# Queries and keys projected once per batch and put into head-group rows by 0/1 selection matmuls, in an attention and mixture-of-experts kernel

## The chip, the cores and the metric

The kernel runs on all 8 NeuronCores of one Trainium2 chip. Each core computes 2 of the 16 batches and holds all the weights; nothing is exchanged between cores. The metric is the device time of one launch in microseconds (us) of the slowest core. TensorE is written PE (its weight loads PEld), VectorE DVE, ScalarE ACT, GpSimd POOL, and SyncE, which issues nearly all DMAs, SP.

## What is computed

Per batch, with x of 512 tokens by 128 channels, 16 heads of 8 channels and 8 experts of 256 hidden units:

```
q = x @ Wq.T + bq ; k = x @ Wk.T + bk ; v = x @ Wv.T + bv     # (B, T, 16 heads, 8)
scores = einsum('bqhd,bkhd->bhqk', q, k) * attn_scale ; masked in chunks of 64
out = softmax(scores) @ v ; x = layernorm(x + out @ Wo.T + bo)
probs = softmax(x @ Wg) ; the best 2 of 8 experts, their shares normalised
y = sum over experts of share * (relu(x @ W1[e] + b1[e]) @ W2[e] + b2[e])
x = layernorm(x + y)
```

The host reverses the order of the 64-token chunks, which makes the mask an ordinary causal one. A head has only 8 channels. To keep fp32 accuracy with the faster fp32r matmuls, each head takes 32 partition rows: three copies of its 8 channels (high part, low part and high part again, in such an order for queries and for keys that the product over the rows is high x high + high x low + low x high), two rows that carry the negated row maximum (keys hold ones there), and 6 empty rows. Four heads make a group of 128 rows. There are 4 groups per batch, 8 in all.

## The kernel before, in words

**Stacking queries and keys.** For each group the kernel makes stacked keys and stacked queries: 16 "parts", numbered n = 2 x group for keys and 2 x group + 1 for queries. The weights come from the host already stacked: 128 columns per part, with every head's 8 columns three times (`wqk`, made at L1221). `project_qk(n, half)` (L616) multiplies them with xT in plain fp32, in two halves of 256 tokens. `high_qk(n)` (L860, ACT) then writes the rounded value, scaled by a 0/1 column so that only the low-part rows get it; `stack_qk(n)` subtracts it from the projection plus bias, which leaves the high part in some rows and the low part in others. `stack_qk` runs on DVE (L1026), and on POOL (L544) for parts 2 to 5; ACT copies those out of PSUM first (L880). `place_keys` (L460, SP) copies each head's 32 key rows by DMA into its own 128-row tile, which is otherwise zero; heads 0 and 1 are copied by ACT (L991).

**The attention pipeline.** All engines follow a plan of slots: `put(slot, stage, ...)` in `plan()` (L97) appends a stage to a slot, and every engine walks the slots in order and executes its own stages. A slot is one third of a head. In slots 0 to 95 PE computes `score_unit` (L665, from `q_full`), ACT the exponential (L902), POOL the causal zeroing (L534), PE the values (L682). The row maxima run 13 to 15 slots ahead: PE `max_unit` (L639, from `q_base`), DVE a fused add and max (L1040). In slots -13 to -1 only the maxima of the first group run. When a group's 12 maxima are done, DVE writes them as two parts (`neg_max`, L1051), PE adds them to the queries (`max_rows`, L653), ACT copies the sum to `q_full` (`put_rows`, L895), and the group's first score can start.

**Where the parts are projected.** Parts 0 to 5 are projected around the start, the first six halves ahead of slot -13 and one half in each slot after it. Parts 6 and 7 take slots -1, -1, 8 and 11; later ones slots first, first + 1, first + 8 and first + 11, where first = 12 x group is the group's first slot. The expert stage of batch 0 and all that follows attention in batch 1 run after slot 96.

**Start-up.** SP loads `wqk` group 0, xT of batch 0, `packed` (biases, scale and small constants), `wqk` groups 1 to 3, `wvo`. POOL builds the identity and clears buffers (L513 to L532). DVE makes the scaled biases (L1015 to L1018), ACT scales the query weights (L855). `load_w2` is at slot -9 of SP's plan; `load_w1` (slot 2) issues x_tok and xT of batch 1 as well. `place_keys(3)` is at slot 3, behind it.

**Elsewhere.** `split_high` (ACT) and `split_low` (POOL) cut the expert weights into parts, 8 pieces at slots 8 to 52; `residual_in(0)` (POOL) is at slot 9.

## Time and profile before

| | |
|---|---|
| time, median of 3 runs | 202.39 us (201.91 to 202.53) |
| the profiled execution's own time | 201.04 us |
| span of its slowest core (core 5) | 199.3 us |
| spans of the 8 cores | 187.3 to 199.3 us |
| PE busy in the span | 172.0 us (86%) |
| DVE busy | 142.8 us (72%) |
| ACT busy | 122.3 us (61%) |
| POOL busy | 86.3 us (43%) |
| granted clock of PE, mean on core 5 | 0.948 |

The profile is of one execution, on its slowest core; the median is of other executions of the same program. A busy share averages stages with different bounds, so the stages have to be read one by one. The granted clock is the share of full speed (2.4 GHz) that PE was given; 0.5 is the lower level, 1.2 GHz.

### The profile page before, as it was taken

How to read it: one execution, taken by the hardware profiler on the slowest of the kernel's cores; microseconds unless marked ns; L12 is line 12 of the kernel's file. 1: busy time of each engine (PE TensorE's matmuls, PEld its weight loads, DVE VectorE, ACT ScalarE, POOL GpSimd, SP SyncE). 2: the span in 40 equal slices, each digit the busy share in tenths (PEclk: the TensorE clock that was granted, in tenths of full speed). 3: DMA queues.
4: the chain of work that ended last, by engine and by line, in shares of the span. 5: the costliest groups of instructions: out<-in, count | busy, mean ns of one | idle time of the engine just before them, and what ended most of it. 6: DMA issues, size and time to landing. Idle time of an engine off the chain costs nothing.

```text
span 199.3 us, 3350 instructions; the slowest of 8 cores (187.3 to 199.3 us)
## 1 busy us (share of the span) xinstructions
PE 172.0 (86%) x1051; PEld 116.3 (58%) x1051; DVE 142.8 (72%) x453; ACT 122.3 (61%) x233; POOL 86.3 (43%) x119
## 2 busy tenths in 40 slices
PE   4879975999999999999997999779679947999860
PEld 2758754667585766857544455537456833678630
DVE  3579799878789887788981040798987319799952
ACT  6296574868596785836656376635755609359711
POOL 8818036534566443231524122365705506358622
PEclk9999999999999999999997599999999995599996
DMA  4412797020200102000000004920000194001001
GB/s 81 133 26 66 168 273 235 2 54 3 53 0 18 39 0 56 0 3 0 2 0 5 0 0 90 264 74 0 0 0 0 38 206 186 0 0 54 0 3 54
DMA packets 6098, 10.89 MB, mean 55 GB/s; under 512 B 1008, under 2 KB 2288, under 8 KB 5824
## 3 DMA queue, kind: packets, MB, share of 16 engines
q1 hardware_dynamic: 6080, 10.67, 20.8%
q8 instruction: 9, 0.15, 0.3%
q14 instruction: 9, 0.07, 0.1%
HBM read 8.14 MB, written 0.56 MB: 44 GB/s over the span
## 4 chain that ended last, share of the span: by engine, by line
PE 55%; DVE 11%; issue 10%; DMA 7%; ACT 6%; POOL 5%; POOLq 1%; ACTq 0%; DVEq 0%
PE ps L678 12%; PE ps L696 11%; PE ps L648 9%; DMA sbc<-shares 6%; PE ps L626 6%; POOL k_head L592 4%; PE ps L782 4%; PE ps L797 3%; DVE ps L1047 3%; DVE hs L1162 2%; PE ps L662 2%; DMA shares<-scT 2%; PE ps L660 1%; ACT k_head L961 1%; PE ps L755 1%
## 5 line engine op out<-in xcount | busy, mean ns | idle before, releaser
L1047 DVE CUSTOM_DVE_ANT_0 ps<-ps,neg 128x512 f32<-128x512 f32 (+3 forms) x128 | 60.5, 512 | 13.4 <-PE ps L648 12.9
L910 ACT ACTIVATE probs<-ps 128x512 f32<-128x512 f32 (+1 forms) x96 | 49.0, 527 | 20.4 <-PE ps L678 20.1
L541 POOL TENSOR_SCALAR_AFFINE_SELECT probs<-probs 128x128 f32<-128x128 f32 x64 | 24.7, 406 | 63.3 <-ACT probs L910 63.3
L678 PE MATMUL ps<-q_full,k_head 128*128 128x512 f32 (+3 forms) x128 | 43.7, 386 | 1.1 <-ACT probs L910 0.6
L592 POOL TENSOR_TENSOR k_head<-hs,k_head 128x512 fp32r<-128x512 f32 x19 | 29.8, 1580 | 29.8 <-ACT k_head L961 29.7
L1162 DVE TENSOR_TENSOR hs<-hs,sbc 128x512 f32<-128x512 f32 x32 | 29.1, 943 | 17.1 <-DMA sbc<-shares 16.2
L648 PE MATMUL ps<-k_head,q_base 128*128 128x512 f32 (+3 forms) x128 | 37.1, 333 | 2.1 <-ACT k_head L991 1.2
L678 PEld LDWEIGHTS ps<-q_full,k_head 128*128 128x128 f32 x128 | 23.2, 194 | 19.9 <-ACT probs L910 10.2
L951 ACT ACTIVATE hs<-ps,packed 128x512 f32<-128x512 f32 x32 | 21.9, 686 | 10.5 <-PE ps L782 10.5
L797 PE MATMUL ps<-k_head,w2h 128*128 128x512 f32 x64 | 26.4, 422 | 2.0 <-DVE k_head L1155 1.0
L961 ACT ACTIVATE k_head<-hs 128x512 fp32r<-128x512 f32 x32 | 19.8, 626 | 13.0 <-DVE hs L1162 12.9
L696 PE MATMUL ps<-probs,v_aug 128*32 128x256 f32 (+2 forms) x384 | 27.3, 365 | 0.4 <-POOL probs L541 0.4
L648 PEld LDWEIGHTS ps<-k_head,q_base 128*128 128x128 f32 x128 | 21.9, 189 | 4.6 <-DVE q_base L1036 1.9
L626 PE MATMUL ps<-xT,wqk 128*128 128x256 f32 x64 | 21.1, 436 | 1.9 <-DMA xT<-xT_in 1.9
L1047 DVE DVE_READ_ACCUMULATOR2_ANT smax<- 128x1 f32 x128 | 18.0, 141 | 0.0
L797 PEld LDWEIGHTS ps<-k_head,w2h 128*128 128x128 f32 x64 | 12.5, 196 | 8.2 <-issue 3.5
L782 PE MATMUL ps<-y1h,w1h 128*128 128x512 f32 x32 | 14.0, 436 | 3.8 <-ACT hs L951 3.8
L626 PEld LDWEIGHTS ps<-xT,wqk 128*128 128x128 f32 x64 | 12.3, 215 | 4.1 <-DMA xT<-xT_in 2.7
L696 PEld LDWEIGHTS ps<-probs,v_aug 128*32 128x32 f32 x384 | 8.1, 109 | 10.9 <-issue 6.2
L782 PE MATMUL ps<-y1h,w1l 128*128 128x512 f32 x32 | 13.1, 410 | 0.0
L797 PE MATMUL ps<-k_head,w2l 128*128 128x512 f32 x32 | 13.1, 410 | 0.0
L782 PE MATMUL ps<-y1l,w1h 128*128 128x512 f32 x32 | 13.1, 409 | 0.0
(116 smaller groups left out, 218.5 us busy)
## 6 DMA issues: line engine op xcount, KB each, us to landing
sbc<-shares SPq DMA_DIRECT2D x16, 256.0 KB, 7.4
sbc<-w_in SPq DMA_DIRECT2D x2, 1024.0 KB, 9.3
k_head<-high SPq DMA_DIRECT2D x30, 64.0 KB, 2.0
wqk<-wqk_in SPq DMA_DIRECT2D x4, 128.0 KB, 4.6
xT<-xT_in SPq DMA_DIRECT2D x2, 256.0 KB, 6.0
x_tok<-x_tok_in SPq DMA_DIRECT2D x2, 256.0 KB, 9.6
out<-o_tok SPq DMA_DIRECT2D x4, 128.0 KB, 1.9
packed<-packed_in SPq DMA_DIRECT2D x1, 146.0 KB, 4.8
```

The source lines that it names most:

```text
L541: G.affine_select(out=v, in_=v, compare_op=ALU.is_ge, fill=0.0, base=0, pattern=pattern, channel_multiplier=-1).then_inc(causal, 1)
L592: G.tensor_tensor(hs_l[:, U % HB, :], hs[:, U % SB, :], hs_h[:, U % HB, :].bitcast(F32), ALU.subtract).then_inc(hs_l_done, 1)
L626: mm = nc.tensor.matmul(qk_bank(n)[1][:, at], wqk[:, g, w, :], xT[:, b, at], start=True, stop=True)
L648: mm = nc.tensor.matmul(max_bank(n)[1][:, at:at + P * (i + 1)], q_base[:, (NG * b + g) % 3, P * i:P * i + P], k_head[:, h, 0:P * (i + 1)], ...
L678: mm = nc.tensor.matmul(ST[n % 2][:, at:at + T - P * i], k_head[:, GH * g + j, P * i:P * i + P], q_full[:, (NG * b + g) % 2, P * i:T], sta ...
L696: mm = nc.tensor.matmul(PV[32 * j:32 * j + 32, q:end], v_aug[:, i, head_of(g, j), :], probs[:, n % 2, j, at:at + end - q], start=(piece == ...
L782: mm = nc.tensor.matmul(hidden_bank(U)[1], w[:, at:at + P], y[:, b, :], start=(k == 0), stop=(k == 2))
L797: mm = nc.tensor.matmul(y_bank(b)[1], w[:, C * u:C * u + C], h[:, U % HB, :], start=False, stop=(k == 2 and u == HU - 1))
L910: A(probs[:, gg % 2, j, at:at + width], ST[n % 2][:, 0:width], ACT.Exp).then_inc(exp_done, 1)
L951: A(hs[:, U % SB, :], hidden_bank(U)[1], ACT.Relu, bias=b1).then_inc(relu_done, 1)
L1047: ins = V.tensor_tensor_reduce(scores, scores, neg[:, T - P * (i + 1):T], 1.0, MASKED, ALU.add, ALU.max, smax[:, GH * g + j, i:i + 1])
L1162: V.tensor_tensor(hs[:, U % SB, :], hs[:, U % SB, :], sbc[:, u // 2, :], ALU.mult).then_inc(hs_done, 1)
```

## The change

The host's arrays stay as they are. Out of the stacked weights the kernel now copies each head's 8 columns once, which gives an ordinary 128-column weight for queries (ACT, scaled) and one for keys (DVE). `project_qk(b, w)` runs once per batch and side, on all 512 tokens. `high_qk(b, w)` (ACT) and `low_qk(b, w)` (DVE) split the result into two fp32r tiles (`y1h` and `y1l`, which are free until the first layer norm). `select(n)` is then two fp32r matmuls of 512 columns per part, with 0/1 matrices (`picks`, kept in `w1l` until the experts need it), that put every head's high and low channels into its rows. `stack_qk(n)` becomes a copy out of PSUM on ACT; parts 1, 3 and 5 are copied by DVE (`stack_queries`). POOL stacks nothing.

At the start POOL clears `w1l` (128 x 2048) ahead of its other clears. DVE writes the picks in six strided copies of the identity and sums two small tables from it, ahead of everything it does with loaded data. The per-channel biases come by four small DMAs from ACT's queue. SP loads the whole of `wqk` in one DMA ahead of xT and `packed`. Batch 1 is projected in slots 9 (keys) and 10 (queries). `split_low` of w1's pieces moves to slots 59, 61, 63 and 65 and waits for the last select. `place_keys(3)` moves to slot 1, ahead of `load_w1`.

```diff
-            for part, slots in ((0, (first, first + 1) if gg else (-1, -1)), (1, (first + 8, first + 11))):
-                for half in range(2):
-                    put(slots[half], "project_qk", 2 * n + part, half)
-                put(max(slots[1], 1), "high_qk", 2 * n + part)
-                put(max(slots[1], 1) + 2, "stack_qk", 2 * n + part)
+            for part, slot in ((0, first if gg else -1), (1, first + 8)):
+                put(slot, "select", 2 * n + part)
+                put(max(slot + 1, 1), "stack_qk", 2 * n + part)
                 if part == 0:
-                    put(max(slots[1], 1) + 2, "place_keys", n)
+                    put(max(slot + 1, 1), "place_keys", n)
...
+    for w, slot in ((1, 9), (0, 10)):
+        put(slot, "project_qk", 1, w)
+        put(slot, "high_qk", 1, w)
+        put(slot, "low_qk", 1, w)
+    for n in range(SELECTED_FIRST, 2 * STARTUP_GROUPS):
+        put(SLOT_FIRST + n - SELECTED_FIRST, "select", n)
+        if stacked_on_vector(n):
+            put(SLOT_FIRST + n - SELECTED_FIRST, "stack_queries", n)
...
-            sp.dma_start(wqk[:, 0], wqk_in[0]).then_inc(wqk_loaded[0], 16)
+            sp.dma_start(wqk[:, :, :, :], wqk_in.rearrange("g p w m -> p g w m")).then_inc(wqk_loaded, 16)
             sp.dma_start(xT[:, 0, :], xT_in[0]).then_inc(xT_loaded[0], 16)
             sp.dma_start(packed[:, :], packed_in).then_inc(packed_loaded, 16)
-            for g in range(1, NG):
-                sp.dma_start(wqk[:, g], wqk_in[g]).then_inc(wqk_loaded[g], 16)
...
+            G.memset(w1l[:, :].bitcast(F32), 0.0).then_inc(picks_zeroed, 1)
...
+            def project_qk(b, w):
+                pe.wait_ge(xT_loaded[b], 16)
+                pe.wait_ge((wq_scaled_done, wk_copied)[w], 1)
+                take(qk_bank(b, w)[0], lowered_qk(b, w))
+                nc.tensor.matmul(qk_bank(b, w)[1], wqk_own[:, w, :], xT[:, b, :], start=True, stop=True).then_inc(qk_done, 1)
+
+            def select(n):
                 b, g, w = n // (2 * NG), n // 2 % NG, 1 - n % 2
+                pe.wait_ge(*lowered_qk(b, w))
+                if n < 2:
+                    pe.wait_ge(picks_set, SPLIT * (n + 1))
+                take(stack_bank(n)[0], stacked(n))
+                for k, part in enumerate((qk_high, qk_low)):
+                    mm = nc.tensor.matmul(stack_bank(n)[1], picks[:, w, k, g, :], part[:, w, :], start=(k == 0), stop=(k == 1))
+                mm.then_inc(select_done, 1)
...
+            dve.wait_ge(ident_set, 1)
+            dve.wait_ge(picks_zeroed, 1)
+            for w in (1, 0):
+                for s in range(SPLIT):
+                    to = picks[:, w, int(s == 2 - w)].rearrange("p g (j r) -> p g j r", r=ROWS)[:, :, :, D * s:D * s + D]
+                    V.tensor_copy(to, ident.rearrange("p (g j d) -> p g j d", g=NG, d=D)).then_inc(picks_set, 1)
...
             dve.wait_ge(packed_loaded, 16)
+            dve.wait_ge(wqk_loaded, 16)
+            V.tensor_copy(own_weights(1), own_columns(1)).then_inc(wk_copied, 1)
+            dve.wait_ge(bias_loaded, 16 * NG)
+            own = bias_in.rearrange("p (w g) -> p w g", w=2)
+            link(V.tensor_tensor(own, own, group_of[:, :].unsqueeze(1).broadcast_to([P, 2, NG]), ALU.mult))
+            link(V.tensor_reduce(bias[:, :], own, AX.X, ALU.add))
+            V.tensor_scalar(bias[:, 0:1], bias[:, 0:1], packed[:, SCALE:SCALE + 1], None, ALU.mult).then_inc(bias_set, 1)
...
+            high_qk(0, 1)
+            high_qk(0, 0)
+            stack_qk(0)
```

## Rows read from the trace of the kernel before

**Rows 1.** Page: shares of the span in the chain that ended last.

```profile
PE 55%; DVE 11%; issue 10%; DMA 7%; ACT 6%; POOL 5%; POOLq 1%; ACTq 0%; DVEq 0%
```

**Rows 2.** Cores: span and mean granted clock.

```profile
core 1: 198.8 us, clock 0.956
core 2: 187.3 us, clock 0.995
core 5: 199.3 us, clock 0.948
```

**Rows 3.** One stretch, core 5: length, then busy us per engine, granted clock, DMA.

```profile
40.00:60.00 20.00, 20.00 (x155) 13.61 (x154) 15.85 (x62) 15.06 (x30) 9.99 (x18) 1.00 0.12 27
```

**Rows 4.** Chain that ended last, core 5: start us, length us, engine, tensor, line, instructions.

```profile
26.16 0.61 DVE high L1036
...
34.07 0.43 PE ps L626 x2
...
57.04 0.40 PE ps L662 x4
...
68.88 0.39 PE ps L662 x4
...
79.40 0.89 PE ps L635 x8
81.57 0.40 PE ps L662 x4
...
176.03 0.70 PE ps L797 x3
```

**Rows 5.** Timeline, first score of slot 12: start, length, engine, line, operation, idle before.

```profile
34.47 0.19 PEld L678 LDWEIGHTS ps<-q_full,k_head 128*128 128x128 f32 x1 [0.37 <-ACT q_full L900]
```

**Rows 6.** Timeline of the start-up, core 5.

```profile
2.18 1.37 SPq L448 DMA_DIRECT2D wqk<-wqk_in  x3
...
5.54 5.49 PE L626 MATMUL ps<-xT,wqk 128*128 128x256 f32 x12 [1.94 <-DMA xT<-xT_in]
6.49 0.40 ACT L855 ACTIVATE wqk<-wqk,packed 128x128 f32<-128x128 f32 x1 [2.21 <-DMA packed<-packed_in]
...
6.91 1.99 DVE L1018 TENSOR_SCALAR bias_lo<-bias,packed 128x4 f32<-128x4 f32 x2
...
7.05 1.80 POOL L531 MEMSET k_head<- 128x2048 f32 x1
...
9.82 1.42 ACT L881 ACTIVATE high<-ps,bias_lo,packed 128x512 fp32r<-128x512 f32 x2
10.61 0.75 DVE L1036 SCALAR_TENSOR_TENSOR high<-ps,bias,high 128x512 fp32r<-128x512 f32 x1 [1.17 <-ACT high L881]
...
11.44 1.28 ACT L991 ACTIVATE k_head<-high 32x512 fp32r<-32x512 f32 x2 [0.20 <-issue]
...
12.22 0.47 PE L648 MATMUL ps<-k_head,q_base 128*128 128x512 f32 x1 [1.19 <-ACT k_head L991]
...
20.32 0.18 DVE L1062 TENSOR_SCALAR nmax<-smax 128x16 fp32r<-128x16 f32 x1
...
21.72 0.60 ACT L900 ACTIVATE q_full<-ps 128x512 fp32r<-128x512 f32 x1 [3.52 <-PE ps L662]
```

**Rows 7.** DMA view of 0 to 12 us, core 5: GB/s in 40 equal slices.

```profile
GB/s 0 0 0 0 0 0 126 222 89 48 212 169 85 12 0 191 279 164 178 231 304 359 341 304 181 65 0 0 0 0 0 0 0 0 0 0 0 0 0 0
```

**Rows 8.** Core 0, one stretch of the start-up, columns as in rows 3.

```profile
12.00:14.00 2.00, 1.79 (x5) 1.54 (x6) 0.78 (x3) 1.95 (x4) 0.00 (x0) 0.54 0.29 66
```

**Rows 9.** Core 0, timeline: its first `put_rows`.

```profile
23.31 0.60 ACT L900 ACTIVATE q_full<-ps 128x512 fp32r<-128x512 f32 x1 [3.87 <-PE ps L662]
```

**Rows 10.** Timeline, core 5, around slot 10.

```profile
30.30 1.32 DVE L1062 TENSOR_SCALAR nmax<-smax 128x16 fp32r<-128x16 f32 x1
...
32.89 0.50 PE L660 MATMUL ps<-q_base,ident_r 128*128 128x512 f32 x1 [2.01 <-DVE nmax L1063]
```

**Rows 11.** Page: DMA issues, count, KB each, us to landing.

```profile
xT<-xT_in SPq DMA_DIRECT2D x2, 256.0 KB, 6.0
```

More of the change, by code:

```diff
@@ L86 @@
 ZERO_STEPS = (2, 1, 1, GH)
-PROJECTED_FIRST = 6
+SELECTED_FIRST = 2
 WARM_UPS = 4
@@ L138, in plan @@
         put(8 + 6 * i, "split_high", i)
-        put(10 + 6 * i, "split_low", i)
+        put(10 + 6 * i if i < W_PIECES // 2 else 59 + 2 * i - W_PIECES, "split_low", i)
     put(9, "residual_in", 0)
@@ L230, in moe_attention_kernel @@
         x_tok = sb("x_tok", [P, B, NT, C])
-        high = sb("high", [P, 3, T], F32R)
+        keys = sb("keys", [P, 2, T], F32R)
         q_base = sb("q_base", [P, 3, T], F32R)
@@ L275, in moe_attention_kernel @@
         y1 = out_sb = o_tok
-        base = [probs[:, 1, n, 0:T] for n in range(2)]
         hs_h, hs_l = k_head[:, 0:HB, :], k_head[:, HB:2 * HB, :]
-        KEYS, QUERIES = (0, 1), 2
+        qk_high, qk_low = y1h, y1l
+        picks = w1l.rearrange("p (w k g m) -> p w k g m", w=2, k=2, g=NG)
         ps = ctx.enter_context(nc.psum_tensor("ps", [P, 8, T], F32))
@@ L288, in moe_attention_kernel @@
         packed_loaded = sem("packed_loaded")
-        wqk_loaded = [sem(f"wqk_loaded{g}") for g in range(NG)]
+        wqk_loaded = sem("wqk_loaded")
+        bias_loaded = sem("bias_loaded")
+        wk_copied = sem("wk_copied")
         wvo_loaded = sem("wvo_loaded")
@@ L542, in causal_head @@
                                     pattern=pattern, channel_multiplier=-1).then_inc(causal, 1)
-            def stack_qk(n):
-                gg, w = n // 2, 1 - n % 2
-                pool.wait_ge(high_done, n + 1)
-                pool.wait_ge(base_done, sum(stacked_on_pool(m) for m in range(n + 1)))
-                low = high[:, KEYS[gg % len(KEYS)] if w else QUERIES, :]
-                G.tensor_tensor(low if w else q_base[:, gg % 3, :], base[n % 2], low.bitcast(F32),
-                                ALU.subtract).then_inc(stack_pool_done, 1)
             def residual_in(b):
@@ L593, in low_hidden @@
                                 ALU.subtract).then_inc(hs_l_done, 1)
-            for n in range(2 * STARTUP_GROUPS):
-                if stacked_on_pool(n):
-                    stack_qk(n)
             stages = {"residual_in": residual_in, "first_scaled": first_scaled, "split_low": split_low,
@@ L668, in score_unit @@
                 if n == 0:
-                    for m in range(2, 4):
+                    for m in (0, 2):
                         pe.wait_ge(*stacked(m))
@@ L828, in _ @@
                 keep_warm(Y)
-            startup = [(n, half) for n in range(2 * STARTUP_GROUPS) for half in range(2)]
-            for n, half in startup[:PROJECTED_FIRST]:
-                project_qk(n, half)
+            for w in (1, 0):
+                project_qk(0, w)
+            for n in range(SELECTED_FIRST):
+                select(n)
             for slot in range(SLOT_FIRST, SLOT_END):
@@ new lines, in _, with high_qk @@
+            act.wait_ge(wqk_loaded, 16)
+            act.wait_ge(packed_loaded, 16)
+            A(own_weights(0), own_columns(0), ACT.Identity, scale=packed[:, SCALE:SCALE + 1]).then_inc(wq_scaled_done, 1)
+            act.wait_ge(bias_set, 1)
+            def high_qk(b, w):
+                act.wait_ge(qk_done, 2 * b + 2 - w)
+                if b:
+                    act.wait_ge(select_done, 2 * NG - w)
+                A(qk_high[:, w, :], qk_bank(b, w)[1], ACT.Identity, bias=bias[:, w:w + 1]).then_inc(high_done, 1)
@@ new lines, in stack_qk @@
+            def stack_qk(n):
+                if stacked_on_vector(n):
+                    return
+                gg, w = n // 2, 1 - n % 2
+                act.wait_ge(select_done, n + 1)
+                if w:
+                    if gg >= 2:
+                        for j in range(GH):
+                            act.wait_ge(keys_in[GH * ((gg - 2) % NG) + j], 16 * ((gg - 2) // NG + 1))
+                    A(keys[:, gg % 2, :], stack_bank(n)[1], ACT.Identity, bias=ones_rows[:, :]).then_inc(stack_done, 1)
+                else:
+                    if gg >= 3:
+                        act.wait_ge(sm_done, UNITS * GH * (gg - 2))
+                        act.wait_ge(mr_done, gg - 2)
+                    A(q_base[:, gg % 3, :], stack_bank(n)[1], ACT.Identity).then_inc(stack_done, 1)
```

141 lines of the change are left out of this document (59 added, 82 removed).

## The prediction, made before the changed kernel was run

> **What bounds the kernel now.** I read the cores first: 187.3 to 199.3 us, with mean granted clocks from 0.995 to 0.948 [rows 2]. So part of the slowest core's time is stretches at the lower clock, which fall differently on each core. Next the chain of waits: over half of it is PE [rows 1]. That is an average, so I go by stage. From 40 to 60 us PE is busy all 20.00 us, DVE 15.85, ACT 15.06 [rows 3]. The chain shows that PE's work adds up there: the last matmuls of `max_rows` stand at 57.04 and 68.88, 11.84 us apart, and at 81.57, 12.69 later; the second interval holds the value projection of batch 1, 0.89 us [rows 4]. Work taken from PE in these groups comes back in full, except where PE is waiting. It waits at the start of each group: at slot 12 PE idles 0.37 us for `q_full`, although half a projection was put into slot 11 to fill that hole [rows 5].
>
> Before slot 0 it is otherwise. The first maximum starts at 12.22 us, the first `neg_max` at 20.32, the first `put_rows` at 21.72 [rows 6]. Between 12.7 and 20.3 DVE does the twelve units back to back; this stretch goes at DVE's pace. Slots 0 to 9 still do: the chain runs over DVE there, a key stacking of 0.61 us among it [rows 4]. What stands ahead of 12.22 us is a serial chain: loads, biases, rounded value, subtraction, key copy, matmul.
>
> **The change in the groups.** Half a projection is 0.43 us in the chain. An fp32r matmul of 512 columns is 0.70 / 3 = 0.23 us [rows 4], so a `select` of two is 0.43 to 0.47: no cheaper than one half. The gain is in second halves that disappear. Those of slots first + 1 of groups 1 to 4 are on PE's path: 4 x 0.43 = -1.7 us. Those of first + 11 (and of slot 11) fill the hole that ends with `q_full` [rows 5]: 0, at most 5 x 0.3 = 1.5 if the copy to `q_full` moved earlier too. Stacking moves from DVE to ACT, which each have 4 to 5 us free in 20 [rows 3]: 0.
>
> Batch 1's projections are new in slots 9 and 10, 2 x 0.43 = 0.86 us each. The first costs its 0.86. The second is queued behind `max_rows` and sits in the hole, which took one half and 0.37 us of idleness, 0.8 in all; but it waits for the keys' bank, which ACT (0.71) and DVE (0.75) must read first. I take +0.6, between 0 and 1.2. Together +1.5, from 0.9 to 2.1.
>
> xT of batch 1 must be there by slot 9. Before, SP issued it ahead of `place_keys(3)`, now behind it, so behind the ACT copy of slot 1 and four key DMAs of about 0.46 us each (the issue rate of 1.37 / 3) [rows 6]. From slot 0 on: 1.5 us to that copy, 1.8 for the four, 1.0 for x_tok and xT, and 6.0 to landing [rows 11] make 10.3 us, against some 9 slots of 0.87 = 7.8. With the 1 MB of w2 landed by then the 6.0 should shrink to about 4: a stall of 0.4, from 0 to 2.5.
>
> In one place a stall could go. `neg_max` of group 1, two tiny DVE operations, begins at 30.30 and its first takes 1.32 us instead of the 0.18 of the one at 20.32 [rows 10, 6], and PE idles 2.01 us behind it. `residual_in` and `split_low` run on POOL just then. The times of loads and slots shift against each other, so I cannot say whether they meet again: 0 or -2.0, taken as -1.0. Taking `stack_qk(6)` off DVE's paced stretch gives -0.7.
>
> **The change in the start-up.** (a) Loads. The keys' weights need all 512 KB of `wqk`, then xT, then `packed`, 914 KB. The slices of 0.3 us add up to that at about 7.0 us [rows 7]; with completion 7.3, against 6.49 for `packed` before [rows 6]. (b) DVE. Its bias operations of four elements, begun at 6.91, took 1.99 us and ended as POOL's clear of 128 x 2048 (7.05, 1.80 long) did [rows 6]: they do not run beside it. The new clear of `w1l` has the same size, so every later clear comes 1.8 us later: one now runs from 6.84 to 8.64, the next from 8.85 to 10.65. The copy of the key weights, ready at 7.3, gets through at 8.8 (7.8 if the picks' copies have pushed POOL back and it slips between two clears, 10.7 if the picks' six copies were themselves held up). (c) PE. The six first halves took 5.49 us, 0.92 each, twice the later 0.43 [rows 6, 4]: PE ran at the lower level, and now it has idled from 3.6 to 8.8. Keys are projected by 8.8 + 1.83 = 10.6, queries by 12.5.
>
> By the Trainium skill, "SBUF — State Buffer", section "SBUF: two separate sides", DVE's two-port copies and any GpSimd instruction take one port pair by an exclusive lock for the whole instruction. The 1.99 us beside the 1.80 us clear agree. By that rule all six copies of the identity are exposed to the clears as well, which is the third case below.
>
> By "TensorE: Matmul & The Clock Gate", section "Part 1: The HAM clock gate", the throttled clock is the default and activity releases it. The 0.92 us halves behind the idle gap agree; by full-speed halves instead the queries would be ready 1.9 us sooner.
>
> (d) The chain from there: the queries' rounded value 0.71 to 13.2; subtraction 0.75 to 14.0; `select(1)` 0.5 to 14.5; the DVE copy of 512 columns, not in the trace, between ACT's 0.60 and DVE's two-input 0.75, taken as 0.7, to 15.2; first maximum at 15.3 [rows 6]. The key side (rounding at 10.7, subtraction to 12.2, `select(0)`, ACT copy and one of the two 0.64 us placements of rows 6) is done at 14.7, not last. So +3.1 us, from +2.1 to +5.0 by (b). (e) Two more DVE copies, of parts 3 and 5, stand in the stretch that goes at DVE's pace: 2 x 0.7 = +1.4 (1.2 to 1.5); POOL did those beside it. (f) Clock. Core 0 had 0.54 from 12 to 14 us and reached `put_rows` at 23.31 instead of 21.72 [rows 8, 9, 6]: 1.6 us. With PE idler this now hits most cores; the slowest core did not have it before: +0.8, from 0 to 1.6.
>
> The other removals (POOL's stackings, ACT's double copies) and the added bias DMAs end before the loads or stand beside DVE's stretch: 0. Moving w1's `split_low` to slots 59 to 65 leaves 20 slots to its first use: 0.
>
> **Sum.** 3.1 + 1.4 + 0.8 (start) - 0.7 - 1.7 + 1.5 + 0.4 - 1.0 (groups) = +3.8 us. Against the profiled execution's own 201.04 (span 199.3 and 1.7 around it) that is 204.8; this execution was 1.35 under the median of 202.39, so the median comes to 206.2.
>
> **The rivals.**
> - *The copies of the picks meet the clears.* DVE gets in only between two POOL instructions, the weight copy comes through at 10.7 and the first maximum at 17.2. Against it: three small DVE operations got through between two clears. 206.2 + 1.9, with the whole clock loss 0.8 more: 208.9.
> - *PE's relief reaches the end.* Place: slots -1 to 59, in which 20 halves (8.6 us) become 10 selects and two projections (6.0). If all 2.6 us pay, the second projection standing in its hole, the `neg_max` stall goes (-2.0), DVE's stacking pays 0.7 and the start costs 2.1 + 1.2: 2.6 + 2.0 + 0.7 against 3.3 gives -2.0, 200.4 us. It decides once the start-up costs less than about 5 us in total with the stall gone. For it: PE is full in these slots [rows 3]. Against it: the idle 0.37 at each group's start.
> - *xT of batch 1 comes late.* With the old 6.0 us landing, 10.3 - 7.8 = 2.5 us of stall at slot 9 instead of 0.4: 208.3. Against it: w2 has landed.
> - *The trade is even*: the stall gone and the clock loss absent, 206.2 - 1.0 - 0.8 and xT in time, with the low end of (b) and (e), 206.2 - 1.0 - 0.8 - 0.4 - 1.2 = 202.8.
>
> **Chances.** Forecast 0.48, own range 204 to 208; picks held up 0.18; xT late 0.10; relief reaches the end 0.16; even trade 0.08. About 0.3% (0.6 us) is what a measurement of this kernel can tell from no change. Faster 0.17, same 0.08, slower 0.75. The low and the high ends of all terms reach about 201 and 213; the range that holds 8 in 10 is 201.4 to 209.6.
>
> **What would show it.** First `max_unit` at 15.3 us (14.3 would say that the weight copy slipped in, 17 that the picks were held up). From there to `neg_max` 8.1 + 1.4 us. First `put_rows` at 27. The row intervals of groups 2 to 4 0.4 us shorter than 11.84, not 1.2. PE idle ahead of the first score of each group for longer than 0.37. A `neg_max` at slot 8 of 0.2 us or again of 1.3. The forecast is wrong if the first score starts before 24 us, or if the groups lose more than 1 us each.

## The result, and the profile after

The changed kernel takes 206.63 us, the median of 4 runs (205.04 to 207.91). The kernel before took 202.15 beside it (201.87 to 202.53). The ratio is 1.0185, with a 95% interval of 1.0136 to 1.0235. So it is slower, by 4.5 us at the medians; whether by more than 2% the interval leaves open. 206.2 was forecast. Ratios here are of executions in the faster of the two states that the cores can run in, medians and ranges of all executions. The sum's total held. Its start-up part held on the mean of the cores (+5.2 us), and its part for the groups had the wrong sign. The profiled execution took 207.91 us.

The page of the changed kernel, first the shares in the chain that ended last, then two groups of instructions (engine, operation, tensors, count | busy us, mean ns | idle before them and what ended it):

```profile
PE 54%; DMA 11%; issue 9%; ACT 9%; DVE 8%; POOL 4%; SPq 2%; POOLq 1%; ACTq 0%; DVEq 0%
...
L702 PE MATMUL ps<-q_full,k_head 128*128 128x512 f32 (+3 forms) x128 | 42.0, 372 | 4.2 <-ACT q_full L928 3.2
...
L641 PE MATMUL ps<-xT,wqk_own 128*128 128x512 f32 x8 | 6.8, 970 | 7.6 <-DVE wqk_own L1053 5.4
```

DMA has gone from 7 to 11% of the chain and DVE from 11 to 8% [rows 1]: the end now hangs more on loads and less on DVE. The projections' matmuls waited 7.6 us. 5.4 of them ended with the copy of the key weights; most of these went by before its data had landed. The scores waited 3.2 us for `q_full`.

Cores of the changed kernel, span and mean granted clock:

```profile
core 0: 206.1 us, clock 0.950
...
core 3: 206.2 us, clock 0.959
...
core 5: 205.6 us, clock 0.960
...
core 7: 196.2 us, clock 0.988
```

Before, 187.3 to 199.3 [rows 2]. The slowest core of before and of after are unlike each other, so I set them side by side by stage. A stage ends with a `put_rows` (ACT's copy to `q_full`).

| stage | before, core 5 | after, core 3 | difference |
|---|---|---|---|
| start to first `put_rows` | 21.72 | 28.63 | +6.9 |
| first interval | 12.10 | 14.13 | +2.0 |
| second | 11.82 | 12.86 | +1.0 |
| third, fourth | 11.84, 11.83 | 11.93, 11.50 | -0.2 |
| fifth to seventh | 12.70, 12.63, 11.11 | 12.67, 12.67, 11.12 | 0.0 |
| from there to the end | 93.6 | 90.7 | -2.9 |

The last line is not the change's work. On two cores with few clock falls that stretch takes 82.8 us in the kernel before (core 2) and 82.8 in a kernel with the change (core 4 of `e2_kept_warm`). Behind 50 us the granted clock falls short of 1.00 by 10.3 us in sum on core 5 before and by 6.8 on core 3 after. So the profiled span rose by 6.9 us where start and groups alone lost 9.7.

The start-up, timeline of core 3 of the changed kernel (start us, length us, engine, line, operation, count, idle before it and what ended that):

```profile
3.40 2.76 DVE L1047 CAST w1l<-ident 128x128 fp32r<-128x128 f32 x6 [0.20 <-POOL w1l L544]
...
4.14 1.87 POOL L550 MEMSET k_head<- 128x2048 f32 x1
...
6.99 1.80 POOL L553 MEMSET v_aug<- 128x2048 f32 x1
7.47 1.39 DVE L1053 COPY wqk_own<-wqk 128x128 f32<-128x128 f32 x1 [1.07 <-issue]
...
9.01 3.75 PE L641 MATMUL ps<-xT,wqk_own 128*128 128x512 f32 x4 [5.42 <-DVE wqk_own L1053]
...
11.16 0.69 ACT L891 ACTIVATE y1h<-ps,bias 128x512 fp32r<-128x512 f32 x1 [3.25 <-PE ps L641]
...
15.59 0.69 DVE L1077 CAST q_base<-ps 128x512 fp32r<-128x512 f32 x1 [1.31 <-PE ps L651]
...
16.34 0.80 PE L672 MATMUL ps<-k_head,q_base 128*128 128x512 f32 x1 [0.78 <-DVE q_base L1077]
...
20.24 0.63 PE L672 MATMUL ps<-k_head,q_base 128*128 128x512 f32 x1
...
22.55 0.40 PE L672 MATMUL ps<-k_head,q_base 128*128 128x512 f32 x1
...
27.23 0.18 DVE L1101 TENSOR_SCALAR nmax<-smax 128x16 fp32r<-128x16 f32 x1
...
28.63 0.60 ACT L928 ACTIVATE q_full<-ps 128x512 fp32r<-128x512 f32 x1 [7.46 <-PE ps L686]
...
36.58 0.18 DVE L1101 TENSOR_SCALAR nmax<-smax 128x16 fp32r<-128x16 f32 x1
```

The copy of 128 x 128 took 1.39 us and came through at 8.86, as POOL's clear of `v_aug` ended at 8.79. PE stood idle until then. Its four matmuls (two for keys, two for queries in the records) took 3.75 us. Rounding (L891) starts at 11.16 where it started at 9.82 [rows 6], and the second rounding at 12.80. The first maximum is at 16.34, and the stretch at DVE's pace ends at 27.23 instead of 20.32. The same matmul of the maxima takes 0.63 us at 20.24 and 0.40 at 22.55: on this core PE leaves the lower level only at 21.9, where the first record of its granted clock begins. The `nmax` operation at slot 8 takes 0.18, on all eight cores; before, it was 1.31 or 1.32 on four cores, core 5 among them [rows 10].

### The profile page after: what moved, and what is told of

Same layout as the page of the kernel before. It is cut to its first block, busy times and chain, and to the rows that moved or that the text cites. A ratio compares the mean times of both kernels' runs of the same rounds, so it can differ in the third digit from the quotient of the medians.

```text
span 206.2 us, 3281 instructions; the slowest of 8 cores (196.2 to 206.2 us)
## 1 busy us (share of the span) xinstructions
PE 172.2 (83%) x1029; PEld 113.8 (55%) x1029; DVE 142.7 (69%) x456; ACT 118.1 (57%) x227; POOL 83.1 (40%) x116
## 4 chain that ended last, share of the span: by engine, by line
PE 54%; DMA 11%; issue 9%; ACT 9%; DVE 8%; POOL 4%; SPq 2%; POOLq 1%; ACTq 0%; DVEq 0%
PE ps L702 12%; PE ps L720 10%; PE ps L672 8%; DMA sbc<-shares 5%; PE ps L806 5%; PE ps L651 4%; PE ps L821 4%; POOL k_head L615 4%; PE ps L641 3%; DMA packed<-packed_in 2%; DMA xT<-xT_in 2%; ACT q_full L928 2%; DVE hs L1201 2%; DMA shares<-scT 1%; ACT probs L938 1%
## 5 line engine op out<-in xcount | busy, mean ns | idle before, releaser
L938 ACT ACTIVATE probs<-ps 128x512 f32<-128x512 f32 (+1 forms) x96 | 49.7, 531 | 23.1 <-PE ps L702 22.7
L702 PE MATMUL ps<-q_full,k_head 128*128 128x512 f32 (+3 forms) x128 | 42.0, 372 | 4.2 <-ACT q_full L928 3.2
L1201 DVE TENSOR_TENSOR hs<-hs,sbc 128x512 f32<-128x512 f32 x32 | 29.2, 944 | 16.5 <-DMA sbc<-shares 15.3
L702 PEld LDWEIGHTS ps<-q_full,k_head 128*128 128x128 f32 x128 | 22.8, 190 | 23.1 <-ACT probs L938 12.0
L989 ACT ACTIVATE k_head<-hs 128x512 fp32r<-128x512 f32 x32 | 19.8, 628 | 12.5 <-DVE hs L1201 12.4
L720 PE MATMUL ps<-probs,v_aug 128*32 128x256 f32 (+2 forms) x384 | 26.4, 355 | 0.4 <-POOL probs L570 0.4
L672 PEld LDWEIGHTS ps<-k_head,q_base 128*128 128x128 f32 x128 | 23.0, 199 | 5.1 <-DVE q_base L1077 1.5
L821 PEld LDWEIGHTS ps<-k_head,w2h 128*128 128x128 f32 x64 | 12.5, 196 | 8.3 <-issue 3.7
L641 PE MATMUL ps<-xT,wqk_own 128*128 128x512 f32 x8 | 6.8, 970 | 7.6 <-DVE wqk_own L1053 5.4
L1194 DVE TENSOR_TENSOR k_head<-hs,k_head 128x512 fp32r<-128x512 f32 x13 | 10.9, 836 | 0.1
```

What stands on the lines that cost most here:

```text
L672: mm = nc.tensor.matmul(max_bank(n)[1][:, at:at + P * (i + 1)], q_base[:, (NG * b + g) % 3, P * i:P * i + P], k_head[:, h, 0:P * (i + 1)], ...
L702: mm = nc.tensor.matmul(ST[n % 2][:, at:at + T - P * i], k_head[:, GH * g + j, P * i:P * i + P], q_full[:, (NG * b + g) % 2, P * i:T], sta ...
L720: mm = nc.tensor.matmul(PV[32 * j:32 * j + 32, q:end], v_aug[:, i, head_of(g, j), :], probs[:, n % 2, j, at:at + end - q], start=(piece == ...
L821: mm = nc.tensor.matmul(y_bank(b)[1], w[:, C * u:C * u + C], h[:, U % HB, :], start=False, stop=(k == 2 and u == HU - 1))
L938: A(probs[:, gg % 2, j, at:at + width], ST[n % 2][:, 0:width], ACT.Exp).then_inc(exp_done, 1)
L989: A(hs_h[:, U % HB, :], hs[:, U % SB, :], ACT.Identity).then_inc(hs_h_done, 1)
```

## The experiments

The theory was: (A) the start-up loses some 5 us, by the held weight copy and PE's lower level; (B) the groups lose because xT comes late, because batch 1's projections wait for a bank, and because ACT's query copy delays `q_full`. The rival to (A) was that other things (DVE's picks, the biases) hold the start. The rival to (B) was that the clock, not the waits, costs the time. Kernels named `e` change the changed kernel, except `e6`, which like the two `b` changes the kernel before.

**Is it the clear that holds the start?** The kernel before, with only the added clear:

```diff
+            G.memset(w1l[:, :].bitcast(F32), 0.0)
```

> The kernel before with one thing added: POOL's clear of 128 x 2048 (w1l) behind the identity, as the change has it. Theory: the DVE bias operations cannot run beside POOL's clears, which are now 1.8 us later, so the biases are ready at 10.7 instead of 8.9, the first rounding starts at 11.6 instead of 9.8 and everything from the first maximum (14.0 instead of 12.2) to the first put_rows (23.5 instead of 21.7) is 1.8 us later. Rival: the bias operations get into a gap between two clears; then the start-up stays within 0.3 us of before.

Measured: 203.72 us in one run. The rounded value starts at 11.56 (9.82 before) and the first maximum at 13.96 on seven of eight cores. Timeline of core 5:

```profile
6.70 1.90 DVE L1016 TENSOR_SCALAR bias<-packed 128x4 f32<-128x4 f32 x1 [3.51 <-DMA packed<-packed_in]
6.77 1.80 POOL L525 MEMSET v_aug<- 128x2048 f32 x1
...
8.65 1.98 DVE L1019 TENSOR_SCALAR bias_lo<-bias,packed 128x4 f32<-128x4 f32 x2
...
8.79 1.80 POOL L532 MEMSET k_head<- 128x2048 f32 x1
...
11.55 0.76 ACT L882 ACTIVATE high<-ps,bias_lo,packed 128x512 fp32r<-128x512 f32 x1
```

The operations of four elements end with a clear, at 8.6 and at 10.6. One added clear costs the start 1.74 us, with nothing of the selection in it. On the eighth core, core 0, they got through a gap: rounding 9.56, first `put_rows` 21.46. The first `put_rows` was expected at 23.5 and came at 24.9 to 26.5 on the seven, since there the clock fell too. That was a miss by 1.4 or more.

**The weight copy on ACT.**

```diff
+            A(own_weights(1), own_columns(1), ACT.Identity).then_inc(wk_copied, 1)
...
-            V.tensor_copy(own_weights(1), own_columns(1)).then_inc(wk_copied, 1)
```

> The changed kernel with the copy of the key weights on ACT instead of DVE. Theory: DVE's copy began at 7.47 and was held until POOL's clear of v_aug ended, to 8.86; ACT is not held by POOL, so the first projection starts at 7.9 or 8.0 instead of 9.01 and the queries are ready at 11.7 instead of 12.8; the first maximum comes at about 15.2 instead of 16.3 (14.8 instead of 15.85 on the cores where the clock rose in time). Rival: something else of the loads (xT) was the last to arrive and the projection starts at 9.0 as before.

Timeline, core 3:

```profile
7.32 0.29 ACT L881 ACTIVATE wqk_own<-wqk 128x128 f32<-128x128 f32 x1
...
7.75 3.75 PE L641 MATMUL ps<-xT,wqk_own 128*128 128x512 f32 x4 [4.16 <-ACT wqk_own L881]
...
14.59 0.50 PE L672 MATMUL ps<-k_head,q_base 128*128 128x512 f32 x1 [0.78 <-DVE q_base L1077]
```

The same copy takes 0.29 us beside the same clear. The projection starts at 7.75 instead of 9.01 and rounding at 10.02 on the typical core instead of 11.16. The maximum is at 14.35 to 14.7 on six cores (15.7 and 15.2 on the others). So the hold costs 1.1 to 1.3 us of the start. Neither the biases nor the picks are a rival: in the changed kernel the biases are ready at 9.33, and the rounding at 11.16 is released by the projection; DVE is done with picks and tables at 6.4, before `packed` has landed (7.4). The time, 205.89 and 210.22 in two runs, tells nothing.

The cores themselves repeat this experiment, as their loads land at different times. In `e7_own_bank`, core 2, the copy just got in before the clear of 7.00; in the changed kernel, core 1, it met the next one:

```profile
6.88 0.25 DVE L1053 COPY wqk_own<-wqk 128x128 f32<-128x128 f32 x1 [0.47 <-DVE group_of L1050]
...
9.00 1.89 DVE L1053 COPY wqk_own<-wqk 128x128 f32<-128x128 f32 x1 [2.59 <-DMA packed<-packed_in]
```

Seven of the profiled kernels have this copy on DVE, which makes 56 cores. On 49 it began between 6.94 and 8.63, and on every one of them it ended between 8.86 and 8.89. On three it began by 6.88 and took 0.25 to 0.44 us. On four it began at 8.83 to 9.02 and ended at 10.9 or later. So a load that lands 0.1 us later can cost the start 1.7 us.

**PE's level.**

```diff
-            for n in range(WARM_UPS):
+            for n in range(WARM_UPS + 14):
```

> The changed kernel with 18 warm-up matmuls at the start instead of 4, which fill PE's idle time from 3.6 us until about 8.8. Theory: PE ran batch 0's two projections at the lower clock because it had idled; warm, they take 0.9 us each instead of 1.9, so the queries are projected near 10.9 instead of 12.8 and the first maximum starts at 14.4 instead of 16.3, if the rounding of the keys is not held by the biases. Rival 1: the biases hold the keys' rounding at about 11 anyway, so only 1 us comes. Rival 2: the clock does not rise for these matmuls, and the first maximum stays at 16.3.

Timeline, core 0; the first line is the dummy matmuls:

```profile
1.52 5.77 PE L848 MATMUL ps<-k_head 128*128 128x512 f32 x18 [1.52 <-DVE k_head L1039]
...
9.02 1.95 PE L641 MATMUL ps<-xT,wqk_own 128*128 128x512 f32 x4 [1.73 <-DVE wqk_own L1053]
...
14.23 0.47 PE L672 MATMUL ps<-k_head,q_base 128*128 128x512 f32 x1 [0.94 <-ACT k_head L1019]
```

The same four matmuls take 1.95 us instead of 3.75, and the maximum comes at 14.23 on seven cores instead of mostly 15.6 to 16.3. So PE's idleness costs the start 1.4 to 2.1 us. The times, 203.89 and 205.26, do not settle what it gives in the end: the changed kernel's own four runs go down to 205.04.

**DVE's two added copies.** Parts 3 and 5 go to ACT.

```diff
-    return n < 2 * STARTUP_GROUPS and n % 2 == 1
+    return n == 1
```

> The changed kernel with query parts 3 and 5 copied out of PSUM by ACT instead of DVE. Theory: the stretch from the first maximum to neg_max goes at DVE's pace, so the two copies of 0.69 us cost 1.4 us; from the first DVE maximum to neg_max it takes 8.7 us instead of 10.06, the rest over the 7.6 of before being PE at the lower clock. Rival: that stretch is paced by PE at the lower clock (ten fp32r matmuls of select more in it), and moving the copies changes it by less than 0.4 us.

Timeline, core 1:

```profile
16.39 0.70 DVE L1086 CUSTOM_DVE_ANT_0 ps<-ps,neg 128x512 f32<-128x512 f32 x1 [0.59 <-PE ps L672]
...
24.01 0.18 DVE L1101 TENSOR_SCALAR nmax<-smax 128x16 fp32r<-128x16 f32 x1
```

The stretch is 7.62 us here; it is 8.50 on the one core of the changed kernel without a clock loss in it (core 7), and 7.59 before [rows 6]. So the copies cost 0.9, not 1.4. One run took 205.74.

**xT of batch 1.** In the changed kernel, core 3, the issues on SP (SPq) and the projection of the keys on PE:

```profile
31.57 2.36 SPq L499 DMA_DIRECT2D k_head<-keys  x4
...
34.58 0.46 SPq L483 DMA_DIRECT2D xT<-xT_in  x1
...
38.76 1.95 PE L641 MATMUL ps<-xT,wqk_own 128*128 128x512 f32 x2 [2.14 <-DMA xT<-xT_in]
```

PE waited 2.14 us there, and the two matmuls took 0.97 each. Windows of the same core (length, busy us and instructions of PE, PEld, DVE, ACT, POOL, then granted clock, DMA share, GB/s):

```profile
38.00:40.00 2.00, 1.25 (x3) 0.71 (x3) 0.00 (x0) 0.00 (x0) 1.93 (x2) 0.73 0.92 245
40.00:42.00 2.00, 2.00 (x7) 1.40 (x6) 0.54 (x1) 1.18 (x2) 0.00 (x0) 0.50 0.90 341
```

The clock falls to the lower level right behind the wait. The wait is 1.1 to 2.5 us on all cores. On cores 0, 3 and 5, with 2.52, 2.14 and 2.22, the clock fell like this and the first interval took 14.1 to 14.9 us instead of 11.4 to 12.2. These three are the slowest cores of the execution. The rival, that the clock and not the wait costs the time, holds in part: taken without its wait, the first interval is 10.35 or 10.36 us on each of the five cores whose clock did not fall, 11.99 on cores 3 and 5 and 12.36 on core 0. So the fall cost 1.6 to 2.0 us beside the wait, and some of it came back on cores 3 and 5 in the second interval (12.9 instead of 13.5). The experiment moves the loads ahead:

```diff
-    put(2, "load_w1")
+    put(-8, "load_w1")
```

> The changed kernel with load_w1 (x_tok, xT of batch 1, w1) at slot -8 of SP's plan, ahead of place_keys(3). Theory: xT of batch 1 came late because SP issued it behind place_keys(3). Then PE's wait for xT ahead of batch 1's first projection (2.14 us on the slowest core, 1.1 to 2.5 over the cores) goes to 0, no core falls to the lower clock between 38 and 46 us (three did), and the time falls from 206.6 by 2 to 3 us, to 204. The price could be that residual_in and split_low meet neg_max again (1.3 us instead of 0.18 for its first operation). Rival: the wait merely covered another one in ACT or DVE at slot 9 (the rounding of the keys, the bank): then the wait moves and the time stays at 206 to 207.

Measured in 4 runs: 205.82 us (205.38 to 207.19), ratio 1.0157 (1.0045 to 1.0268), which is not clear of the 1.0185 of the change itself. The wait is gone on all cores, but only three of them show the first interval that this should give, 10.29. The other five took 11.5. Timeline, core 6:

```profile
35.39 1.32 DVE L1101 TENSOR_SCALAR nmax<-smax 128x16 fp32r<-128x16 f32 x1
35.40 1.27 POOL L576 TENSOR_TENSOR x_tok<-x_tok,bo 128x512 f32<-128x512 f32 x1
```

With x_tok loaded earlier, `residual_in` on POOL begins as DVE comes to `neg_max`, and the stall of before is back: a tiny operation of 1.32 us that ends with POOL's. So the changed kernel was free of that stall because x_tok came late; it had traded one wait for the other. On cores 0, 2 and 6 the clock then fell in the second interval (14.3 us instead of 13.5). That no core falls, and 204 us, was a miss.

**ACT's query copy and the start of a group.** Changed kernel, core 3, around slot 34, ACT and PE:

```profile
66.60 0.61 ACT L910 ACTIVATE q_base<-ps 128x512 fp32r<-128x512 f32 x1
...
67.55 0.64 ACT L928 ACTIVATE q_full<-ps 128x512 fp32r<-128x512 f32 x1
68.24 0.19 PEld L702 LDWEIGHTS ps<-q_full,k_head 128*128 128x128 f32 x1 [1.10 <-ACT q_full L928]
68.24 0.49 PE L702 MATMUL ps<-q_full,k_head 128*128 128x512 f32 x1 [0.90 <-ACT q_full L928]
```

The copy to `q_base` is for a later group, yet it stands ahead of the copy to `q_full` that PE waits for. PE's matmuls idle 0.90 us here. The 0.37 of before [rows 5] is the idleness of the weight load, whose like is 1.10 here: before, the half projection of slot 11 kept the matmuls busy up to the first score, with no idle time. The experiment puts the query copy two slots later:

```diff
-                put(max(slot + 1, 1), "stack_qk", 2 * n + part)
+                put(max(slot + 1, 1) + 2 * part, "stack_qk", 2 * n + part)
```

> The changed kernel with stack_qk of the query parts 7 to 15 two slots later on ACT (slot first + 11 instead of first + 9), behind put_rows instead of ahead of it. Theory: the 0.6 us copy queued ahead of put_rows delays q_full and lets PE idle 0.4 to 0.9 us at each group's start, which is where the relief of the removed halves went. Then the row intervals 3 and 4 (11.92 and 11.50 us in the changed kernel, 11.83 before) become 11.4 and 11.4, the second falls from 13.50 by 0.3 to 0.5, and the idle time ahead of the first score returns to about 0.4. Rival: the intervals are paced by ACT or DVE as a whole, and moving one copy by two slots leaves them within 0.1.

Timeline, core 3:

```profile
64.02 0.60 ACT L928 ACTIVATE q_full<-ps 128x512 fp32r<-128x512 f32 x1
64.67 0.19 PEld L702 LDWEIGHTS ps<-q_full,k_head 128*128 128x128 f32 x1 [0.61 <-ACT q_full L928]
64.67 0.50 PE L702 MATMUL ps<-q_full,k_head 128*128 128x512 f32 x1 [0.40 <-ACT q_full L928]
```

The idleness of the matmuls falls to 0.40, which is the hole that the half projection used to fill. On all cores the third interval goes from 11.93 to 11.45, the fourth from 11.50 to 11.46 and the fifth from 12.67 to 12.33. The idle times of the matmuls at the ends of these intervals fall by nearly the same amounts, on core 3 from 0.90, 0.44 and 0.77 to 0.40 each. The second stayed at 13.49, where 0.3 to 0.5 less was expected: a miss, it is held by something else. One run took 207.69; its start-up and xT waits are unchanged.

**The bank of batch 1.** Changed kernel, core 4, second interval:

```profile
39.38 1.10 PE L641 MATMUL ps<-xT,wqk_own 128*128 128x512 f32 x2 [0.47 <-DVE y1l L1071]
...
42.13 0.47 PE L651 MATMUL ps<-y1h,w1l 128*128 128x512 f32 x1 [0.96 <-DVE y1l L1071]
```

The queries' projection waits 0.47 us for DVE to read the keys out of the bank, and the select behind it waits 0.96 for the queries. With a bank of its own for the queries, projected in slot 13:

```diff
-            return ("Y", Y) if b or w else ("M", M)
+            return ("Y", Y) if w else ("M", M)
...
-    for w, slot in ((1, 9), (0, 10)):
+    for w, slot in ((1, 9), (0, 13)):
```

> The changed kernel with batch 1's query projection in slot 13 and in bank M, instead of in slot 10 and in bank Y behind the keys. Theory: the second row interval (13.50 us against 11.83 before) holds the projection itself (0.86), its wait for the keys' subtraction (0.46) and the wait of select(8) for the queries' subtraction, since both use bank Y (0.96 on the slowest core). With a bank of its own both waits go: 12.6 to 12.8. Rival: the queue of ACT (two roundings, two exponentials, put_rows) is what the interval waits for, and it stays above 13.2.

On six of eight cores the second interval is 12.65 us instead of 13.50, inside what was expected; on cores 4 and 6, whose clock fell, it is 12.32 and 14.45. So the bank and the slot together cost 0.85; the run moves both and does not part them. The times, 205.05 and 213.75, tell nothing.

**The stall of before, cured alone.** The kernel before, with POOL's work three slots later:

```diff
-        put(10 + 6 * i, "split_low", i)
-    put(9, "residual_in", 0)
+        put(13 if i == 0 else 10 + 6 * i, "split_low", i)
+    put(12, "residual_in", 0)
```

> The kernel before with two of POOL's operations later: residual_in(0) in slot 12 instead of 9 and the first split_low in slot 13 instead of 10. Theory: on six of eight cores of the kernel before they held neg_max of group 1 (0.53 or 1.32 us for an operation that takes 0.18), and the first row interval was 12.0 to 12.1 us on these and 10.91 on the others. With POOL free then, the operation takes 0.18 on all cores and the interval is 10.9 on all; the time falls by about 1 us, to 201.3. Rival: another POOL operation (causal zeroing) meets it instead, or DMAs pace the stretch, and the interval stays at 12.

Measured in 5 runs: 198.28 us (197.89 to 199.46) against 202.19, ratio 0.9862 (0.9788 to 0.9935). Timeline, core 3:

```profile
31.95 0.18 DVE L1062 TENSOR_SCALAR nmax<-smax 128x16 fp32r<-128x16 f32 x1
32.16 0.19 DVE L1063 SCALAR_TENSOR_TENSOR nmax<-smax,nmax 128x16 fp32r<-128x16 f32 x1
...
35.01 1.28 POOL L556 TENSOR_TENSOR x_tok<-x_tok,bo 128x512 f32<-128x512 f32 x1
```

On cores 2, 3 and 5 the operation takes 0.18 us, POOL's work comes 3 us later, and the first interval is 9.96 to 9.99 us. 10.9 was expected, the time of the two cores that were taken to be free of the stall. They were not. Kernel before, core 0:

```profile
31.88 0.18 DVE L1062 TENSOR_SCALAR nmax<-smax 128x16 fp32r<-128x16 f32 x1
32.10 1.13 DVE L1063 SCALAR_TENSOR_TENSOR nmax<-smax,nmax 128x16 fp32r<-128x16 f32 x1
```

There `residual_in` (31.89 to 33.19) held the second operation of `neg_max` instead of the first, for 0.94 us more than the 0.19 of `b1`, and that is the difference between 10.91 and 9.97. So the whole stall of core 5 before was worth 2.1 us (12.10 against 9.97). On the other five cores of `b1` the first operation takes 0.52 and the interval 11.2, with a clock fall at 28 to 32 us; on core 4 it ends with POOL's causal zeroing (30.53 to 31.30), the rival of the expectation. The medians differ by 3.9 us; the ratio puts the gain at 1.3 to 4.3, so nothing clear of noise is left beyond the stall.

**All repairs together, and what remains.** The changed kernel with `e1` to `e5`, `e7` and the move of POOL's work of `b1`:

> The changed kernel with every single repair together: loads ahead of place_keys(3), 18 warm-ups, key weights copied by ACT, query parts 3 and 5 copied by ACT, later query parts copied behind put_rows, batch 1's query projection in its own bank in slot 13, residual_in(0) and the first split_low three slots later. Theory: first maximum at 13.3 (before 12.2), seven to eight us to neg_max, first put_rows at 22.5 to 22.8 (before 21.7), row intervals 10.3, 12.7, 11.45, 11.45, 12.33; against the kernel before on its clean cores (10.9, 11.8, 11.8, 11.8, 12.7) that makes +1.0 at the start, -0.6, +0.9, -0.4, -0.4, -0.4: within 0.5 us of before where that has no stall, some 1.2 better where it has. About 200 to 202 us against 202.3. Rival: the selection itself costs at the start what cannot be repaired, and the kernel stays 1% or more above before.

Measured in 6 runs: 199.39 us (199.05 to 200.46) against 202.04, ratio 0.986 (0.9815 to 0.9905). Timeline, core 6:

```profile
9.08 1.49 ACT L892 ACTIVATE y1h<-ps,bias 128x512 fp32r<-128x512 f32 x2 [1.04 <-PE ps L641]
...
13.33 0.47 PE L672 MATMUL ps<-k_head,q_base 128*128 128x512 f32 x1 [1.15 <-ACT k_head L1020]
```

Rounding is now earlier than before (9.1 to 10.2, against 9.8), and the maximum is still later (13.3 to 14.2, against 12.22): select, copy and placement stand between them. The first `put_rows` comes at 22.8 to 25.9, where 22.5 to 22.8 was expected, as the clock still fell on four cores: a miss. The second interval is 12.60, a little better than the 12.7 expected, and the time is below the 200 to 202.

The same for the kernel before: `b1`, and two dummy matmuls behind the first six halves.

```diff
+            for n in range(2):
+                nc.tensor.matmul(SM[0][:, 0:T // 2], xT[:, 0, 0:P], xT[:, 0, 0:T // 2], start=True, stop=True)
```

> The kernel before with POOL's two operations later (198.28 us by itself) and two more fp32 matmuls of 256 columns behind the first six halves, in PE's idle gap from 10 to 12.2 us. Theory: the clock fell at 12 to 14 us on four of eight cores because of that gap, at 1.6 us each; with the gap filled it falls on fewer, the first put_rows comes at 21.7 on all, and the time falls by up to 1 us more, to 197.5 to 198. Rival: the slowest core is set by falls of the clock behind the attention, and the median stays within 0.5 us of 198.3.

Measured in 7 runs: 198.25 us (197.03 to 199.08), ratio 0.9806 (0.9752 to 0.986). Timeline, core 0:

```profile
9.84 1.03 PE L833 MATMUL ps<-xT 128*128 128x256 f32 x4
```

No core loses clock before 20 us, and all eight reach the first `put_rows` at 21.70 or 21.71; four of them came at 23.3 to 23.9 before [rows 9]. The intervals are 9.97 and 11.83 on seven cores. But the median is that of `b1` (198.28), and the intervals of the two ratios overlap: its slowest core lost 10.0 us of clock behind 50 us. So a clean start of all cores gained nothing that these runs can show.

The last one has the changed kernel's own start-up and only the groups repaired (`e1`, `e3`, `e7`, POOL's move):

> The changed kernel with only the repairs of the groups: loads ahead of place_keys(3), later query copies behind put_rows, the own bank in slot 13, POOL's two operations later; the start-up is the changed kernel's. Theory: put_rows at 26.3 to 28.6 as in the changed kernel, then row intervals 10.3, 12.7, 11.45, 11.45, 12.33, which is 1.0 us less than a clean core of before (10.9, 11.8, 11.8, 11.8, 12.7 sum to 59.1, these to 58.2), so nearly all of the remaining loss is the start-up. Rival: the collisions only move, and the first two intervals stay at 11.5 and 13.5.

One run took 202.45 us. On all eight cores the intervals are 10.08, 12.64, 11.45, 11.46 and 12.33, with no clock loss between 30 and 50 us. The first `put_rows` is at 26.3 to 28.6, as in the changed kernel. So the groups' losses are repaired, and what is left of the start-up eats the repair.

## Why the prediction was right, and where it was not

**Its start-up.** +5.3 us and a first `put_rows` at 27 were forecast. The cores reach it at 26.27 to 29.00. The mean is 27.9 against 22.65 before, so +5.2; core 3 against core 5 is +6.9.

- (a), (b) The loads and the held copy: ready at 7.3 and through at 8.8 forecast; begun at 7.3 to 8.3 on seven cores and through at 8.86 or 8.87 on all seven. On core 1 `packed` landed at 8.9, and the copy came through at 10.9. `e6` and `e5` show the hold from both sides, 1.74 us for an added clear and 1.1 to 1.3 for the copy taken off DVE. The Trainium skill, "SBUF — State Buffer", section "SBUF: two separate sides", calls the shared port pair an exclusive lock; the traces agree, with 1.39 us on DVE and 0.29 on ACT for this copy.
- (c) PE at the lower level: queries done at 12.5 forecast, 12.76 measured. `e2` shows the 1.8 us of it. The Trainium skill, "TensorE: Matmul & The Clock Gate", section "Part 1: The HAM clock gate", says that the throttled clock is the default and activity releases it; 3.75 against 1.95 us agrees.
- (d) The first maximum: 15.3 forecast, 15.6 to 16.3 on seven cores, 17.5 on core 1, whose copy met the second clear. The matmul chain behind the rounding was priced at full speed. The subtraction of the queries begins at 13.53, where 13.2 was reckoned, but then 1.31 us pass between the subtraction and the copy where 0.5 was set for the select, and 0.80 against 0.47 for the maximum's matmul shows PE still slow. This term missed by up to 1.0.
- (e) DVE's copies: 0.9 instead of 1.4 (`e4`).
- (f) Clock: the stretch took 8.50 us on core 7 and 9.3 to 10.1 on the seven others, so 0.8 to 1.6 us more on each. The term 0.8 was the low end. On cores 0, 3 and 5, with 10.1, PE stays at the lower level until 21.6 to 22.0, by the lengths of its matmuls. On cores 1, 2, 4 and 6 the granted clock falls to 0.50 for 3.4 us between 15.5 and 20.7. With (d) it makes the start-up's excess on the slow cores.

**Its groups.** -1.5 us was forecast. The five intervals took 61.0 us on core 7, 63.1 on core 3 and 64.7 on core 0, against 60.3 on core 5 before. The mean over the cores rose by 2.0. Of the forecast's own signs of being wrong, one was met in part: on core 3 the first interval lost 2.0 us and the second 1.0, more than it allowed a group, and the others nothing like it. Three steps failed, and a fourth came out for a reason that was not foreseen.

- *Stacking on ACT costs 0.* ACT has room on average [rows 3], but it does its copies in the order of the plan, and the query copy stood ahead of the one that PE waits for. It took back most of the -1.7 of the second halves: the third interval gained nothing, the fourth 0.33, the fifth 0.03. `e3` shows it: -0.38 per group comes out once the copy is moved. The step "the row intervals 0.4 shorter" holds only in that repaired form. That the halves of first + 11 give nothing was right, though the 0.37 read for it was the weight load's: without them PE's matmuls idle 0.40 us even in `e3`.
- *Batch 1's projections, +1.5.* The second interval took 13.50 instead of 11.83, so +1.67 net, although a second half was gone from it. The wait for the bank was in the sum, but not the wait of the select behind it; `e7` takes 0.85 off. The keys' projection, priced at its 0.86, shows only once the wait for xT and the stall are gone: from `neg_max` to `put_rows` it is then 2.14 us in `e9` and 1.40 in `b2`.
- *xT late, +0.4.* The rival's wait of 2.5 us was right for core 0, and the others had 1.1 to 2.2. The landing was as forecast: about 4 us, 3.1 to 4.5 measured from the start of the issue. What was short is the time ahead of it. On core 3 the key DMAs began 2.2 us after the first score instead of 1.5, and each took 0.59 us of issue, not 0.46 (2.36 / 4). The clock fall behind the wait was in neither number; it cost 1.6 to 2.0 us more in that interval on three cores.
- *The stall at `neg_max`.* That it goes was right, on all cores. Its size in the kernel before was right too, 2.1 us (`b1`), not the 1.2 that a comparison with cores 0 and 2 gives, as these were held in the second operation. But it went only because x_tok was late (`e1`), and the wait for xT took its place. Taken as half of 2.0, it was a choice between two values.
- DVE's relief, -0.7: from the first `put_rows` to `neg_max` it is 7.96 us on core 7, against 8.58 on core 5 before, so 0.6. Right.

**Why the time still came out.** In part by luck. On the profiled slowest cores start and groups lost 9.7 us where 3.8 was forecast, and the part behind them, which the change does not touch, gave 2.9 back: the slowest core before had a clean start (21.72) and an expensive end, 10.3 us of clock lost behind 50 us. Over all cores of the two profiled executions the last `put_rows` came 7.3 us later on the mean, and the spans grew by 7.3 on the mean and by 6.9 at the largest. The median time rose by only 4.5, as the profiled execution of before was 1.1 us under its median and that of the changed kernel 1.3 over its own. In the other three executions of the changed kernel the mean span is 200.0 to 200.7 us, against 201.8 in the profiled one. So the groups missed by some 3.5 us on the mean, and the total agrees by what the slowest cores owed to the end of the kernel, which was not in the sum, and by the spread between executions, of which the sum had only that of before. How the part of a delay that falls on other cores than the last is lost in a time that is the largest of eight was not tested.

**The rivals.** *Picks meet the clears* (208.9): the last two of the six copies did, and ended with the clear of `k_head` at 6.1. It cost nothing, as the loads landed later. The time of this rival, a weight copy through at 10.7 and a maximum at 17.2, came on one core (10.9 and 17.5), by a late load. *xT late* (208.3): the wait came, beside the forecast, not in place of it. *Relief reaches the end* (200.4): no; the start-up alone forbids it. But with the repairs of `e8` 199.4 us was reached, by the way it described: a start-up that costs less than 5 and the stall gone. *Even trade* (202.8): `e9` came near it with its one run, with other terms.

**What the change is worth by itself.** Both kernels repaired, start-up aside: 10.08 + 12.60 + 11.45 + 11.45 + 12.33 = 57.9 us with the change (`e8`), 9.97 + 11.83 + 11.83 + 11.83 + 12.70 = 58.2 without it (`b2`). Three group starts give back 0.38 each; the projections of batch 1 take 0.8 in the second interval. The start costs 1.1 us or more at the first maximum even repaired. The kernel before, repaired, is the fastest of all, 198.25 against 199.39.

**Open.** What decides on which core the clock falls behind 50 us, and why the clock did not fall on core 6 of the changed kernel behind a wait of 1.88 us.

## What to carry to other kernels

Removing matmuls from a full engine pays only as far as the first engine behind it delivers in the right order: look at what stands in the queue ahead of the copy that PE waits for, not at the engine's mean share. A load or a clear that is moved in the start-up should be priced by what it does to PE's idleness, since PE pays a second time in its clock. A core that seems free of a stall has to be looked at instruction by instruction before it serves as the measure of the stall. And a time over eight cores has to be read core by core, for before as well, as the core that ends last may owe it to another stage.

## What was not expected of the hardware

- Not every DVE operation is held by a clear of POOL. Four of the six strided copies of 128 x 128 were done by 4.26 us; the last two began at 4.18 and 4.32, beside the clear of `k_head` (4.14 to 6.01), and took 1.90 and 1.83 us. In the changed kernel a `TENSOR_SCALAR` of 128 x 1 ran in 0.21 us at 9.12, beside a clear of 9.00 to 10.80, and the cast of 128 x 8 behind it took 1.58. Operations of four elements were held for 1.8 to 2.0 in `e6`, core 5.
- The start of PE's full speed can be read from the lengths of its matmuls where the profile has no record of the granted clock. The four projection matmuls of the changed kernel's core 3, 9.01 to 12.76, took 0.94 us each and those of `e2` 0.49. The clock records of core 3 begin at 21.9 us and those of core 7 at 13.9, and just there the matmuls become faster (on core 3 from 0.63 to 0.40, as shown above; on core 7 a select's from 0.80 at 12.68 to 0.50 at 14.33). A window ahead of the first record is printed with a clock of 1.00, which is not a reading.
- Waits of PE of 2.14, 2.22 and 2.52 us, which ended at 38.8 to 39.2 us, were followed by half speed for 3.4 us, on core 0 for 6.8. Waits of 1.08 to 1.31 us on cores 1, 2, 4 and 7, and of 1.88 us on core 6, were not.
